# Attention scores in a fused layer kernel: four 64x64 TensorE tiles in place of two 128x64 tiles, and the transposed products moved next to the direct ones

**Trace summary.** The page is one execution under the profiler, slowest core; times in us unless marked ns, Lnnn a source line. Parts: engine busy times, 40 slices in busy tenths (PEclk is TensorE's granted clock), DMA queues, the critical chain, the costliest instruction groups (busy, mean ns, idle before and its releaser), DMA issues.

```text
span 478.7 us, 14893 instructions
## 1 busy us (share of the span) xinstructions
PE 381.4 (80%) x5434; PEld 334.8 (70%) x5434; DVE 238.9 (50%) x914; ACT 232.5 (49%) x537; POOL 183.6 (38%) x195
## 2 busy tenths in 40 slices
PE   0879699999999886869879991489985799699940
PEld 0558689688699573658779991177774699599940
DVE  5469668579568656475111201656877642121105
ACT  8579475765845642323434450376740335155420
POOL 5400210310043354074746564101176627645660
PEclk9999899999999897979979996589986599799985
DMA  8657796995772002012133012300011221331118
GB/s 315 264 166 244 238 310 200 286 298 155 251 214 100 29 20 63 6 42 74 60 100 96 26 40 86 106 1 1 1 53 45 76 57 64 99 94 45 31 32 261
DMA packets 51638, 55.62 MB, mean 116 GB/s; under 512 B 6347, under 2 KB 40275, under 8 KB 51314
## 3 DMA queue, kind: packets, MB, share of 16 engines
q1 hardware_dynamic: 47026, 46.18, 31.5%
q0 software_dynamic: 4544, 8.50, 5.5%
HBM read 23.29 MB, written 31.10 MB: 114 GB/s over the span
## 4 chain that ended last, share of the span: by engine, by line
PE 55%; DVE 14%; issue 8%; DMA 8%; POOL 7%; ACT 5%; SPq 3%; POOLq 0%; DVEq 0%; ACTq 0%
PE PS L828 12%; PE PS L665 4%; POOL XS L514 4%; PE PS L718 4%; PE PS L811 3%; PE PS L565 3%; PE PS L813 3%; PE PS L812 3%; PE PS L617 2%; PE PS L650 2%; PE PS L644 2%; POOL YY L526 2%; PE PS L995 2%; DMA QKM<-YY 2%; PE PS L581 2%
## 5 line engine op out<-in xcount | busy, mean ns | idle before, releaser
L526 POOL DMA_INDIRECT YY<-HYS,ID x78 | 76.6, 982 | 61.4 <-ACT HYS L1210 42.8
L828 PE MATMUL PS<-WB,HYS 128*128 x624 | 91.8, 294 | 0.0
L446 POOL TENSOR_TENSOR SM<-VE,NHALF 128x4 f32<-128x4 f32 x24 | 25.1, 1046 | 153.0 <-DVE VE L1322 139.2
L1193 ACT ACTIVATE HYS<-PS 128x512 f32<-128x512 f32 x78 | 46.8, 600 | 74.1 <-PE PS L813 74.0
L828 PEld LDWEIGHTS PS<-WB,HYS 128*128 128x128 f32 x624 | 80.4, 202 | 1.3
L514 POOL DMA_INDIRECT XS<-W1R,SLOT x64 | 63.0, 985 | 40.1 <-DVE SLOT L1492 22.7
L811 PE MATMUL PS<-QKM,WA 128*128 128x128 bf16 x312 | 61.9, 227 | 3.0 <-DVE QKM L1634 2.3
L1634 DVE COPY QKM<-PS 128x1024 bf16<-128x1024 bf16 (+1 forms) x20 | 13.5, 677 | 98.4 <-PE PS L786 98.4
L813 PE MATMUL PS<-QKM,WA 128*128 128x128 bf16 x312 | 62.2, 228 | 0.0
L812 PE MATMUL PS<-QKM,WA 128*128 128x128 bf16 x312 | 61.6, 226 | 0.0
L1375 DVE TENSOR_REDUCE NM<-PS 128x8 bf16<-128x512 f32 x64 | 41.1, 683 | 24.5 <-PE PS L617 24.4
(11 more groups left out here) (191 smaller groups left out, 714.6 us busy)
## 6 DMA issues: line engine op xcount, KB each, us to landing
XS<-SPARE SPq DMA_DIRECT2D x32, 524.0 KB, 6.2
QKM<-XS SPq DMA_DIRECT2D x78, 65.5 KB
QKM<-YY SPq DMA_DIRECT2D x16, 256.0 KB, 4.5
QK<-HLD SPq DMA_DIRECT2D x12, 288.0 KB, 4.5
QKM<-HLD SPq DMA_DIRECT2D x48, 72.0 KB, 3.0
HLD<-HL SPq DMA_DIRECT2D x24, 136.0 KB, 2.8
W1R<-in_W1t SPq DMA_DIRECT2D x1, 2048.0 KB, 11.6
WB<-in_W2t SPq DMA_DIRECT2D x1, 2048.0 KB, 15.0
```

The costliest lines, as they stand in the source:

```text
L446: nc.gpsimd.tensor_tensor(SM[:, k, o:o + c], VE[:, o:o + c], NHALF[:, o:o + c], ALU.pow) \
L526: pool.indirect_dma_start(out=YY[f], out_offset=to, in_=YS[n % NY][:, i, :], in_offset=None, bounds_check=NPAIRS - 1, oob_is_err=False) \
L828: last = mm(o, HF[n % 3][:, k, :], WB[:, e, k, :].rearrange("p o c -> p (o c)"), start=k == 0, stop=k == KF - 1)
L1193: fn(HF[n % 3], PS[:, n % 3, :].rearrange("p (k s) -> p k s", k=KF), ACT.Silu).then_inc(s["f_hf"], 1)
```

**Old kernel.**

| what | value |
|---|---|
| three runs: median (lowest to highest) | 480.58 us (477.64 to 480.6) |
| profiled execution: time / span | 480.5 us / 478.7 us |
| TensorE matmul busy | 381.4 us (80%) |
| VectorE / ScalarE / GpSimd busy | 238.9 / 232.5 / 183.6 us |
| mean granted TensorE clock | 0.897 |
| first and last products of `scores` start at | 25.8 and 165.3 us |
| products of `scores`: wait for one DMA of `QK` | 4.2 us, once |
| products of `scores_t`: all waits in 25 to 172 us | 1.3 us |

**Reference program.**

```python
for i in range(0, S, w2):                 # windows of 64 tokens, every 32
    start, end = max(0, i - w4), min(S, i + window_size - w4)
    qw, kw, vw = q[:, start:end] * scale, k[:, start:end], v[:, start:end]
    attn = softmax(einsum('bqd,bkd->bqk', qw, kw))
    wo = einsum('bqk,bkd->bqd', attn, vw)
    ...                                   # overlapping windows are blended
```

**Modification.** Each padded copy now holds two heads: copy 0 has heads 0 and 2 of a group, copy 1 heads 1 and 3, so `QKM` has two copies and not four. A product takes the 64 rows of two heads (`k`), a window of 64 stationary tokens, and 2 x 64 moving columns. Both forms go through one function: 16 products instead of 8, each 64x64 with 128 columns instead of 128x64 with 256, in the order group, row half, window, so that four consecutive ones have different quarters of the array. The two row halves write two banks, and both banks are complete only after the last group. The transposed products of unit n-1 now follow the scores of unit n; the values and `between` come after them, and then the 32 small matmuls with the maxima. The scores wait for both halves' maxima of the unit before at once, and the transposed ones for both exponentials. `weighted` reads the new order of heads. The zero fill of `QKM` is half as long, and a later buffer (`YL`) that lay in it has its own memory.

```diff
-        QKM = sb("QKM", [P, 2, 2, 4, NG, SPAN], BF16)
+        QKM = sb("QKM", [P, 2, 2, 2, NG, SPAN], BF16)
...
-                        sp.dma_start(QKM[rows, m, half, i], QK[rows, m, half]).then_inc(s[f"a_{'qk'[m]}{half}"], 16)
+                        sp.dma_start(QKM[rows, m, half, i % 2], QK[rows, m, half]).then_inc(s[f"a_{'qk'[m]}{half}"], 16)
...
-                for k in range(2):
-                    if u:
-                        pe.wait_ge(s["a_nm"], 2 * (u - 1) + k + 1)
-                    for g in (2 * k, 2 * k + 1):
+                if u:
+                    pe.wait_ge(s["a_nm"], 2 * u)
+                head_products(u, 0, 0, "a_s")
+
+            def head_products(u, m, bank, name):
+
+                t = u % NU
+                h = t // 4
+                for g in range(NG):
+                    for k in range(2):
+                        rows = slice(64 * k, 64 * k + 64)
                         for w in range(2):
                             c = C0[t] + WIN * w - CUT * h
-                            o = PS[64 * w:64 * w + 64, k, (g % 2) * 256:(g % 2) * 256 + 256]
-                            last = mm(o, QK[:, 0, h, g, c:c + WIN], QKM[:, 1, h, :, g, c:c + WIN],
-                                      start=g % 2 == 0, stop=g % 2 == 1, skip_group_check=True)
-                    last.then_inc(s["a_s"], 1)
+                            last = mm(PS[64 * w:64 * w + 64, bank + k, P * g:P * g + P], QK[rows, m, h, g, c:c + WIN],
+                                      QKM[rows, 1 - m, h, :, g, c:c + WIN], start=g == 0, stop=g == NG - 1,
+                                      skip_group_check=True)
+                        if g == NG - 1 and name:
+                            last.then_inc(s[name], 1)
...
             def scores_t(u):
 
                 b, t = divmod(u, NU)
-                h = t // 4
                 if t % 4 == 0:
-                    pe.wait_ge(s[f"a_q{h}"], 16 * 4 * (b + 1))
+                    pe.wait_ge(s[f"a_q{t // 4}"], 16 * 4 * (b + 1))
+                if u:
+                    pe.wait_ge(s["a_pf"], 2 * u)
+                head_products(u, 1, 2, None)
+
+            def less_maxima(u):
+
                 for k in range(2):
-                    if u:
-                        pe.wait_ge(s["a_pf"], 2 * (u - 1) + k + 1)
-                    for g in (2 * k, 2 * k + 1):
-                        for w in range(2):
-                            c = C0[t] + WIN * w - CUT * h
-                            o = PS[64 * w:64 * w + 64, 2 + k, (g % 2) * 256:(g % 2) * 256 + 256]
-                            mm(o, QK[:, 1, h, g, c:c + WIN], QKM[:, 0, h, :, g, c:c + WIN],
-                               start=g % 2 == 0, stop=False, skip_group_check=True)
                     pe.wait_ge(s["a_nm"], 2 * u + k + 1)
                     for i in range(8):
...
                 if n < B * NU:
                     scores(n)
+                if 1 <= n <= B * NU:
+                    scores_t(n - 1)
+                if n < B * NU:
                     values(n)
                 between(c, t)
                 if 1 <= n <= B * NU:
-                    scores_t(n - 1)
+                    less_maxima(n - 1)
...
-            n = 4 * NG * SPAN // 2
+            n = 2 * NG * SPAN // 2
```

More of the change, by code:

```diff
@@ L272, in program @@
         XG = [xg[:, 4 * XROW * i:4 * XROW * (i + 1)].rearrange("p (t c) -> p t c", c=XROW) for i in range(3)]
-        yl = qkm[:, 6400:6400 + B * TB * TOP_K * D * 2].bitcast(F32)
+        yl = sb("YLB", [P, B * TB * TOP_K * D])
         YL = [yl[:, TB * TOP_K * D * c:TB * TOP_K * D * (c + 1)].rearrange("p (j k d) -> p j k d", j=TB, k=TOP_K)
@@ L369, in fetch @@
                     for i in range(4):
-                        sp.dma_start(QKM[32 * i:32 * i + 32, m, half, i], rows[i, :, :, o:o + SPAN]) \
+                        sp.dma_start(QKM[32 * i:32 * i + 32, m, half, i % 2], rows[i, :, :, o:o + SPAN]) \
                             .then_inc(s[f"a_{'qk'[m]}{half}"], 16)
@@ L659, in weighted @@
                 n = 2 * VW
-                for p in range(NPAIR):
-                    if p in (0, NPAIR // 2):
-                        pe.wait_ge(s["a_pf"], 2 * u + 1 + p // (NPAIR // 2))
+                for i in range(NPAIR):
+                    k, g = divmod(i, NG)
+                    p = 2 * g + k
+                    if g == 0:
+                        pe.wait_ge(s["a_pf"], 2 * u + 1 + k)
                     for hh in range(2):
-                        c = P * p + WIN * hh
+                        c = P * i + WIN * hh
                         last = mm(PS[64 * hh:64 * hh + 64, 4, n * p:n * p + n], PF[:, u % 2, c:c + WIN],
```

**Predicted.** TensorE was taken to bound the first attention, VectorE close behind; 0.44 us saved per unit, less tile-shape changes and uncovered subtractions, left about 0.15 us in 32 units, some 5 us: 475.5 us, range 465 to 486.

**Effect.** The kernel now needs 2.3% more time.

The changed kernel takes 488.34 us, the median of 4 runs (486.88 to 492.56); the kernel before, timed beside it, took 479.45 us. The ratio is 1.0234, 95% interval 1.0172 to 1.0296: slower, and whether by more than 2% the interval leaves open. Ratios here are estimated from a kernel's fast executions alone, as some executions are slower than the others whatever the kernel, and they need not equal the quotient of two medians. The profiled execution took 486.88 us with a span of 485.0 us. In a later repeat, in the last pair of experiments, the change came to 1.0122 of before (1.0055 to 1.0190), so the loss is between 0.6 and 3%.

The account below looks back on a forecast made before the run.

Parts of the forecast that it names:

- the better chance on faster: Whole kernel: chance 0.48 of faster by over 1%, 0.34 of within 1%, 0.18 of slower by over 1%.
- TensorE sets the pace, so a shorter product shortens the unit: First attention: TensorE, busy 19.91 of 20 and 24.32 of 25 us, sets the pace; products fall from 0.88 to 0.44 us.
- VectorE as close behind: First attention, second stretch: VectorE is busy 22.54 of 25 us, so part of a gain would run into it.
- the strongest way to slower: Quarter tiles' weight loads go one after another, 0.41 us per sixteen; about 0.3 us per unit added, 490 us; slower 0.18.
- 0.44 us saved on the products: Score products of each unit: four quarter tiles stream at once, half the columns pass per tile, 0.88 falls to 0.44 us.
- changes of tile shape: Each unit: one or two added changes of tile shape at 0.12 us each give back 0.12 to 0.24 us.
- subtractions without cover: Each unit: all 32 subtractions in a row lose the 256-column products covering their weight loads, maybe 0.1 us.
- about 0.15 us net per unit: First attention: what is left of the 0.44 us gain in each of 32 units, some 5 us in all.

Follow-up runs that it names:

- the last pair of experiments: The change repeated, and the change with filler matmuls in 20 of 32 units, both on one chip: 1.0122 and 1.0096 of the kernel before.

**Why the prediction was wrong.**

**What was forecast and what came.** The forecast was 475.5 us, with 465 to 486 and the better chance on faster. Measured were 488.34 us, 2.3% slower than before (1.7 to 3.0%); a later repeat gave 1.2% (0.6 to 1.9%).

**The main cause.** The quarter tiles (64x64) shorten TensorE's work in a stage whose pace TensorE does not set alone, so next to nothing is gained, and with them TensorE spends far more time at half clock (about 49 us and not 14) and runs more instructions. That the tiles and not the order make the loss is shown. What each of the two costs is an estimate: 2 to 10 us for the clock, 3.7 us for the instructions, against a loss of 8.9 us, in the repeat 5.6 us. No kernel was run that has quarter tiles at full clock without added work, and none with quarter tiles came back to the time of before.

The clock: between 25 and 200 us the mean granted clock fell from 0.96 to 0.86, that is from about 14 to about 49 us at the lower level, where a unit's weighted sums take 1.68 us and not 0.92. The first attention ended 11.7 us later, at 195.9 instead of 184.2 us. With the quarter tiles but the old order the kernel took 1.017 of before at a mean clock of 0.84; with the new order but the old tiles it took 0.999 of before at 0.94. Filler matmuls ahead of each unit's scores, with results that are then overwritten, brought the clock back to 0.95, and their 13.8 us of work left the time where it was, 488.1 us; in 20 of 32 units, on the same chip as the repeat, the median was 2.5 us below that of the change, with intervals that overlap. The same full filler cost the kernel before 3.8 us (0.8%); the change lost 1.1% with it, and 2.3% and in the repeat 1.2% without it. So the clock that came back made up for the filler and for that difference, 0.9 to 2.0% of 480 us or 4 to 10 us; by the medians it is 2 to 5 us. Not all of it shows in the total: 5.4 of the 11.7 us came back in later stages, for a reason that is not shown.

The instructions: with the old tiles in the new order, each product cut in two, the kernel has as many instructions as the change and takes 1.008 of before (1.003 to 1.013), 0.78% of 480 us = 3.7 us, at a mean clock of 0.94. In its trace the first attention ends at 188.9 us, 4.7 us later than before, where the new order alone made 0.7 us.

**The step that failed first: TensorE sets the pace, so a shorter product shortens the unit.** The forecast read this from a busy share of 97% and more at full clock. Ten units at full clock took 46.0 us before and 46.0 us after (45.4 in the repeat), while TensorE's idle time in them rose from 1.5 to 3.7 us. VectorE's and ScalarE's steps come in the order of the program, and TensorE waited for the normalised context and for the exponentials. The forecast named VectorE as close behind, but let it take only a part of the gain. VectorE is not full either, 35.6 of the 46.0 us; it is the steps of VectorE and ScalarE and the issue between them that came onto the chain, 13.4 us and not 8.7, as TensorE's part of it fell from 37.4 to 32.6 us. The kernel before shows from the other side that TensorE sets the pace only in part: 4.3 us more TensorE work lengthened its ten units by 2.0 us, and 13.8 us more cost the whole kernel 3.8 us.

**The step that was missing: the granted clock.** The sum was worked out at full clock throughout, and the strongest way to slower did not name the clock either. In the trace of the kernel before, the lower level follows a wait of 4.2 us for one transfer, in which TensorE stood idle from 51.5 to 55.7 us, so the risk could be read there; the granted clock (third figure from the end) of the microseconds from 56 us on:

```profile
56.00:57.00 1.00, 1.00 (x15) 1.00 (x13) 0.85 (x2) 0.17 (x1) 0.00 (x0) 0.58 1.04 392
57.00:58.00 1.00, 1.00 (x30) 1.00 (x27) 0.93 (x5) 0.83 (x3) 0.01 (x1) 0.50 1.10 385
```

**The saving in the change's own parts was put too small, not too large.** The forecast was 0.44 us saved on the products, less 0.12 to 0.24 for changes of tile shape and 0.1 for subtractions without cover: about 0.15 us net per unit. Where nothing waits, scores to weighted sums went from 1.62 to 1.35 us, 0.27 us saved. All 32 products take 0.57 us, the forecast's 0.44 and about one change of shape; the 32 subtractions still take about 0.50 us, so nothing was lost there. The Trainium skill, "TensorEngine Tiling (Array Packing)", Tiling Modes, says that different tiles can load weights and multiply in parallel; the trace agrees, with 32 weight loads of quarter tiles in 0.48 us, where 16 of half tiles took 0.41 us. The forecast's own way to slower, the weight loads of the four tiles going one after another, giving 490 us, came near the measured time by a mechanism that did not occur.

**A second term that was not in the sum: more instructions.** The change adds 512 matmuls and as many weight loads. In the run with the cut products, holes ahead of or inside the weighted sums that no semaphore explains rose from 1.0 to 3.2 us, and to 2.9 us in the change (2.4 us in the repeat). That these holes are instruction fetches was not tried: the transfers of the queue that carries instructions rose from 47 to 51 packets, which fits and doesn't prove it.

**What stays open.** The kernel with the cut products has as much busy time from 25 to 200 us as the change, and more time in holes that no semaphore explains (8.6 against 5.2 us), yet its mean clock is 0.94 and not 0.86. That is no comparison of equal work, as busy time at half clock holds less of it: in the ten units at full clock TensorE is idle 1.5 us with the cut products and 3.7 us with the change. The idle time in these units is not the whole of it either: it is 2.1 us with the quarter tiles in the old order, at a mean clock of 0.84, and 2.1 us with the old tiles in the new order, at 0.94. So the lower clock goes with the quarter tiles; what in them brings it is not settled here.

**What to carry to other kernels.**

A busy share near 100% of overlapping matmuls does not show that TensorE alone sets the pace; compare how long several units take, or add overwritten matmuls, and see how much of them reaches the end. Before TensorE is given less to do in a stage that other engines pace with it, look at where the granted clock already falls; there the saved time can come back as work at half speed. An edit that doubles the number of instructions has a price of its own, which the same split without the new shape measures.

**What the runs showed that was not expected.**

- Extra work can come without extra time: with 13.8 us of overwritten matmuls the changed kernel took 488.11 us and without them 488.34 us (timed apart, each with a spread of some 6 to 9 us), with the low clock going from about 49 to 17 us. Ten units that were at full clock anyway took 48.8 us with them and 46.0 us without, so the work itself was not free.
- The same TensorE busy time goes with different clocks: 156.57 us at 0.94 with halved 128x64 products, 156.09 us at 0.86 with quarter tiles, over the same 175 us; at the lower level the same busy time holds less work.
- The low clock comes in stretches: once down, it stayed so for 3 to 14 us in the first attention of these traces. Over the whole kernel VectorE's maxima waited 24.4 us for their scores before and 30.8 us after, which fits that a unit at the lower level holds up other engines too.
